# Attention stage of a four-stage sequence kernel: projections of eight heads at once, one ring of seven PSUM banks, three tiles a head, a new order

**Profile.** The page is one execution under the profiler, slowest core; times in us unless marked ns, Lnnn a source line. Parts: engine busy times, 40 slices in busy tenths (PEclk is TensorE's granted clock), DMA queues, the critical chain, the costliest instruction groups (busy, mean ns, idle before and its releaser), DMA issues. The chain is left out here.

```text
span 1558.7 us, 31096 instructions
## 1 busy us (share of the span) xinstructions
PE 1450.6 (93%) x10256; PEld 1053.1 (68%) x10256; DVE 1098.7 (70%) x2693; ACT 800.4 (51%) x2367; POOL 751.5 (48%) x1035
## 2 busy tenths in 40 slices
PE   3689999999999999999999999987998999988996
PEld 2358777777787777877877778775554545555675
DVE  5579889789898897898988988964544444445345
ACT  1547667758666677576766775743110233331121
POOL 0536675675666756757667567545001012223232
PEclk8889999999999999999999999999999777698999
DMA  1221130112211302122113021110211900001413
GB/s 44 75 67 28 48 74 22 54 41 55 54 28 48 74 22 54 33 62 54 29 47 74 22 54 33 28 20 1 88 31 42 363 1 1 1 1 38 143 52 115
DMA packets 128653, 82.67 MB, mean 53 GB/s; under 512 B 92304, under 2 KB 110992, under 8 KB 128368
## 3 DMA queue, kind: packets, MB, share of 16 engines
q1 hardware_dynamic: 125152, 73.46, 17.2%
q0 software_dynamic: 2256, 6.18, 1.1%
q10 hardware_dynamic: 1088, 1.05, 0.2%
HBM read 62.90 MB, written 17.74 MB: 52 GB/s over the span
## 5 line engine op out<-in xcount | busy, mean ns | idle before, releaser
L903 DVE SCALAR_TENSOR_TENSOR dr_acc<-dr_pp,dr_wh,dr_acc 128x509 f32<-128x509 f32 (+2 forms) x384 | 277.8, 744 | 67.2 <-ACT dr_acc L763 61.3
L1122 PE MATMUL dr_pp<-xnT,dr_wh 128*128 128x512 f32 x512 | 241.2, 605 | 10.7 <-DMA dr_wh<-in_w_head 5.4
L718 POOL TENSOR_TENSOR dr_ds<-dr_dl,dr_hs 128x512 f32<-128x512 f32 x48 | 50.6, 1054 | 228.4 <-ACT dr_dl L866 228.4
L1122 PEld LDWEIGHTS dr_pp<-xnT,dr_wh 128*128 128x128 f32 x512 | 93.8, 193 | 94.3 <-issue 76.1
L763 ACT ACTIVATE dr_acc<-dr_pp,dr_wh 128x512 f32<-128x512 f32 x128 | 86.4, 691 | 105.7 <-PE dr_pp L1122 101.7
L1277 PE MATMUL dr_pp<-dr_wo,xn 128*128 128x256 f32 x512 | 121.3, 380 | 4.1 <-issue 4.1
L1154 PE MATMUL dr_pp<-dr_wh,xnT 128*128 128x256 f32 x512 | 121.6, 387 | 0.0
L1277 PEld LDWEIGHTS dr_pp<-dr_wo,xn 128*128 128x128 f32 x512 | 93.4, 190 | 21.3 <-issue 11.4
L1154 PEld LDWEIGHTS dr_pp<-dr_wh,xnT 128*128 128x128 f32 x512 | 97.5, 195 | 13.6 <-issue 1.0
L1947 POOL TENSOR_SCALAR_AFFINE_SELECT at_pT<-at_pT 128x128 f32<-128x128 f32 x128 | 36.1, 292 | 143.3 <-ACT at_pT L2094 142.3
L730 POOL TENSOR_TENSOR xn<-xn,dr_zs 128x512 f32<-128x512 f32 x64 | 81.6, 1274 | 44.6 <-DVE xn L1097 44.6
(11 more groups left out here) (291 smaller groups left out, 3621.8 us busy)
## 6 DMA issues: line engine op xcount, KB each, us to landing
dr_rows<-gt_rows SPq DMA_DIRECT2D x64, 256.0 KB, 3.8
dr_wh<-in_w_head SPq DMA_DIRECT2D x16, 776.0 KB, 5.9
ex_w<-in_moe SPq DMA_DIRECT2D x18, 608.0 KB, 13.1
dr_wo<-in_w_out SPq DMA_DIRECT2D x16, 256.0 KB, 2.8
dr_sorted_x<-ex_zero SPq DMA_DIRECT2D x1, 3999.0 KB, 29.9
so_xt<-dr_sorted_x SPq DMA_DIRECT2D x3, 1032.0 KB, 10.2
m_w<-in_moe SPq DMA_DIRECT2D x8, 384.0 KB, 3.0
dr_blocks_l<-dr_nl SPq DMA_DIRECT2D x128, 16.0 KB, 1.7
```

What stands on the lines that cost most here:

```text
L903: ins = dve.scalar_tensor_tensor(acc[q][:, back:], flat(ps)[:, 0:S - back], wh[at.ps][:, col:col + 1], acc[q][:, back:], ALU.mult, ALU.add)
L1122: mm = pe.matmul(flat(ps), wh[at.ps][:, w0:w0 + P], k.xnT[:, kt, b * S:(b + 1) * S], start=(kt == 0), stop=(kt == KT - 1))
```

**Starting point.**

| | before |
|---|---|
| median of three runs | 1561.65 us |
| profiled execution, its own time | 1560.53 us |
| its span | 1558.7 us |
| TensorE busy | 1450.6 us (93%) |
| VectorE busy | 1098.7 us (70%) |
| ScalarE busy | 800.4 us (51%) |
| GpSimd busy | 751.5 us (48%) |
| mean granted TensorE clock | 0.952 |

**Computes.**

```python
    qkv = x @ w_attn                                   # x: layer norm of the stage's input
    q, k, v = jnp.split(qkv, 3, axis=2)                # each to 16 heads of 16 channels
    att = jnp.einsum('bhqd,bhkd->bhqk', q, k) * (1.0 / math.sqrt(HD))
    att = jnp.where(causal[None, None], att, -jnp.inf)
    att = jax.nn.softmax(att, axis=-1)
    y = jnp.einsum('bhqk,bhkd->bhqd', att, v)
    return y.transpose(0, 2, 1, 3).reshape(Bc, Tc, Dc) @ w_proj   # added to the residual
```

**Patch.** One projection now gives eight heads, two to each 32 partitions, and two copies scale it by masks that keep the even or the odd heads, so that groups are (eight heads, sequence, parity). All products except the one that gathers the output take banks from one ring of seven. The two short tiles of a head (of 256 and 128 columns) share a bank, with one signal for both. The value products move in between the scores of the first step; the projections stand one to a step, after the second batch; the products with the values stand behind the whole of a step's scores and weights, with the turn of the maxima after the first four of them.

```diff
-NQ = AH // QUAD
+OCT = 2 * QUAD
+NO = AH // OCT
 SLOT = P // QUAD
-MROW = AD
-GROUPS = [(Q, b) for Q in range(NQ) for b in range(B)]
+MROW = (AD, 0)
+GROUPS = [(o, b, e) for o in range(NO) for b in range(B) for e in range(2)]
 NG = len(GROUPS)
 NUNIT = CH * QUAD
-QK_COLS = KT * NQ * 2 * P
+QK_COLS = KT * NO * 2 * P
 AW_COLS = QK_COLS + KT * D
-
-
-BATCH = 4
-NBATCH = NUNIT // BATCH
-UNITS_S = [(qt, r) for qt in reversed(range(CH)) for r in range(QUAD)]
-UNITS_W = [(kb, r) for kb in range(CH) for r in range(QUAD)]
+M_QSCALE, M_KMULT, M_KADD = S, S + 2, S + 4
+S_TILES = ((3,), (2,), (1, 0))
+W_TILES = ((0,), (1,), (2, 3))
+NTILES_G = len(S_TILES) * QUAD
 STEPS = NG + 2
+FILL0 = {0: [("v", 0, 0)], 1: [("v", 1, 0)], 2: [("v", 2, 0), ("v", 3, 0)]}
 
 
 def attn_order():
 
-    order = [("v", j, 0) for j in range(NT // 2)]
-    order += [("proj", which, (0, b)) for b in range(B) for which in "qk"]
+    def proj_in(step):
+        o, b = divmod(step // 2 + 1, B)
+        return [("proj", "qk"[step % 2], (o, b))] if o < NO else []
+
+    order = [("proj", which, (0, 0)) for which in "qk"]
     for step in range(STEPS):
-        for k in range(NBATCH + 2):
-            for i in range(BATCH):
-                if step < NG and k < NBATCH:
-                    order.append(("s", step, BATCH * k + i))
-                if 1 <= step <= NG and 1 <= k <= NBATCH:
-                    order.append(("w", step - 1, BATCH * (k - 1) + (i + 2) % BATCH))
-            if k == 0 and step >= 2:
+        scores, weights = step < NG, 1 <= step <= NG
+        for t in range(len(S_TILES)):
+            for i in range(QUAD):
+                if scores:
+                    order.append(("s", step, (t, i)))
+                if weights:
+                    order.append(("w", step - 1, (t, (i + 2) % QUAD)))
+            if step == 0:
+                order += FILL0[t]
+            if t == 0 and step >= 2:
                 order.append(("yb", step - 2, 0))
-            if step == NG and k == 2:
+            if t == 1:
+                order += proj_in(step)
+            if step == NG and t == 1:
                 order += [("yt", 0, kt) for kt in range(KT)]
-            if step == NG and k == 4:
-                order += [("pr", 0, j) for j in range(2)]
-            if k == NBATCH and step < NG:
-                order.append(("mt", step, 0))
-            if 1 <= step <= NG and k in (3, 5):
-                if k == NBATCH + 1 and step // 2 + 1 < NQ:
-                    order += [("proj", which, (step // 2 + 1, step % 2)) for which in "qk"]
-                order += [("pv", step - 1, BATCH * (k - 3) + i) for i in range(2 * BATCH)]
-        if step == 0:
-            order += [("proj", which, (1, 0)) for which in "qk"]
+        if weights:
+            order += [("pv", step - 1, (0, r)) for r in range(QUAD)]
+        if scores:
+            order.append(("mt", step, 0))
+        if step == NG:
+            order += [("pr", 0, j) for j in range(2)]
+        if weights:
+            order += [("pv", step - 1, (kb, r)) for kb in range(1, CH) for r in range(QUAD)]
         if step == NG + 1:
             order += [("yt", 1, kt) for kt in range(KT)] + [("pr", 1, j) for j in range(2)]
     return order
...
-RING = 5
-RING_AT = {what: j for j, what in enumerate(w for w in ATTN_ORDER if w[0] in ("s", "w"))}
-RING_OF = {j: what for what, j in RING_AT.items()}
+RING = 7
+BANK_AT = {what: j for j, what in enumerate(w for w in ATTN_ORDER if w[0] != "pv")}
+BANK_OF = {j: what for what, j in BANK_AT.items()}
...
+        def bank_of(*what):
+            return ps_u[BANK_AT[what] % RING]
...
+        def parts(tiles, t, size):
+
+            out, at = [], 0
+            for x in tiles[t]:
+                out.append((x, at, size(x)))
+                at += size(x)
+            return out
+
+        def s_parts(t):
+            return parts(S_TILES, t, lambda qt: (qt + 1) * P)
+
+        def w_parts(t):
+            return parts(W_TILES, t, lambda kb: S - kb * P)
+
+        W_OF = {kb: (t, at) for t in range(len(W_TILES)) for kb, at, _ in w_parts(t)}
...
-
-            def select(g, i):
-                u = W_AT[g, i]
+            pool.memset(ex.zero[:, 0:D], 0.0).then_inc(ex.s_zero, 1)
+            pool.memset(ex.zero[:, D + 1:], NOBODY).then_inc(ex.s_zero, 1)
+            pool.tensor_copy(ex.zero[:, D:D + 1], k.c(C_SPARE, 1)).then_inc(ex.s_zero, 1)
+
+            def select(g, at):
+
+                u = W_AT[g, at]
                 pool.wait_ge(s_exp, u + 1)
-                blk = pT[u % NPT][:, 0:P]
-                pool.affine_select(blk, blk, [[1, P]], ALU.is_ge, 0.0, base=0,
-                                   channel_multiplier=-1).then_inc(s_sel, 1)
-
-            for _, g, i in W_SEQ:
-                select(g, i)
+                blocks = w_parts(at[0])
+                for kb, first, _ in blocks:
+                    blk = pT[u % NPT][:, first:first + P]
+                    ins = pool.affine_select(blk, blk, [[1, P]], ALU.is_ge, 0.0, base=0, channel_multiplier=-1)
+                ins.then_inc(s_sel, 1)
+
+            for kind, g, at in ATTN_ORDER:
+                if kind == "w":
+                    select(g, at)
...
             def bank_free(*what):
-                j = MISC[what]
-                if j >= 2:
-                    pe.wait_ge(s_free[j % 2], j // 2)
-                return ps_m[j % 2]
-
-            def unit_free(*what):
-
-                j = RING_AT[what]
+                j = BANK_AT[what]
                 if j >= RING:
-                    kind, g, i = RING_OF[j - RING]
-                    if kind == "s":
-                        pe.wait_ge(s_max, NUNIT * g + i + 1)
+                    before = BANK_OF[j - RING]
+                    if before[0] == "s":
+                        pe.wait_ge(s_max, S_AT[before[1:]] + 1)
+                    elif before[0] == "w":
+                        pe.wait_ge(s_exp, W_AT[before[1:]] + 1)
                     else:
-                        pe.wait_ge(s_exp, W_AT[g, i] + 1)
+                        used(pe, *before)
                 return ps_u[j % RING]
...
             def proj(which, at):
-                Q, b = at
+                o, b = at
+                if BANK_AT["proj", which, at] == 0:
+                    pe.wait_ge(s_w, 16)
                 ps = bank_free("proj", which, at)
                 for kt in range(KT):
-                    w0 = wcol(kt, Q, "qk".index(which))
+                    w0 = wcol(kt, o, "qk".index(which))
                     mm = pe.matmul(ps[:], w[:, w0:w0 + P], k.xnT[:, kt, b * S:(b + 1) * S], start=(kt == 0),
                                    stop=(kt == KT - 1))
                 mm.then_inc(s_full, 1)
 
-            def score(g, i):
-                Q, b = GROUPS[g]
-                qt, r = UNITS_S[i]
-                if i == 0:
+            def score(g, at):
+                o, b, e = GROUPS[g]
+                t, r = at
+                if at == (0, 0):
                     for which in "qk":
-                        used(pe, "proj", which, (Q, b))
-                ps = unit_free("s", g, i)
+                        used(pe, "proj", which, (o, b))
+                ps = bank_free("s", g, at)
                 rows = slice(SLOT * r, SLOT * (r + 1))
-                t0 = b * S + qt * P
-                pe.matmul(ps[:, 0:(qt + 1) * P], qT[Q % 2][rows, t0:t0 + P],
-                          kT[Q % 2][rows, b * S:b * S + (qt + 1) * P], start=True, stop=True).then_inc(s_score, 1)
-
-            def weight(g, i):
-                Q, b = GROUPS[g]
-                kb, r = UNITS_W[i]
+                for qt, first, n in s_parts(t):
+                    t0 = b * S + qt * P
+                    mm = pe.matmul(ps[:, first:first + n], qT[e][rows, t0:t0 + P], kT[e][rows, b * S:b * S + n],
+                                   start=True, stop=True)
+                mm.then_inc(s_score, 1)
+
+            def weight(g, at):
+                o, b, e = GROUPS[g]
+                t, r = at
                 used(pe, "mt", g, 0)
-                ps = unit_free("w", g, i)
+                ps = bank_free("w", g, at)
                 rows = slice(SLOT * r, SLOT * (r + 1))
-                t0 = b * S + kb * P
-                pe.matmul(ps[:, 0:S - kb * P], kT[Q % 2][rows, t0:t0 + P], qA[g % 2][rows, kb * P:],
-                          start=True, stop=True).then_inc(s_wt, 1)
-
-            def pv(g, i):
-                Q, b = GROUPS[g]
-                kb, r = UNITS_W[i]
-                u = W_AT[g, i]
-                if i == 0:
+                for kb, first, n in w_parts(t):
+                    t0 = b * S + kb * P
+                    mm = pe.matmul(ps[:, first:first + n], kT[e][rows, t0:t0 + P], qA[g % 2][rows, kb * P:],
+                                   start=True, stop=True)
+                mm.then_inc(s_wt, 1)
+
+            def pv(g, at):
+                o, b, e = GROUPS[g]
+                kb, r = at
+                t, first = W_OF[kb]
+                u = W_AT[g, (t, r)]
```

(181 more changed lines are left out.)

17 lines of the change are left out of this document (6 added, 11 removed).

**Estimate beforehand.** It took TensorE's round trip over VectorE or ScalarE through five banks, with other products in the same queue, as the bound. Steps 35 us, head 12 and tail 2 made -49 us: 1513 us, range 1493 to 1541.

**After the run.** Run time went down by 3.6%.

The changed kernel takes 1502.34 us (median of four runs, 1495.08 to 1502.91) against 1562.7 us before in the same comparison: ratio 0.9637, 95% interval 0.9597 to 0.9677, 60 us faster. The profiled executions have spans of 1501.0 and 1558.7 us.

| stretch | before, us | after, us | difference |
|---|---|---|---|
| up to the first product of the stage | 1203.01 | 1203.73 | +0.7 |
| head, to the first turn of the maxima | 26.66 | 20.12 | -6.5 |
| seven steps, turn to turn | 145.64 | 91.89 | -53.7 |
| tail, to the first product of the norm | 24.37 | 24.26 | -0.1 |
| the stages behind | 159.0 | 161.0 | +2.0 |

A forecast was written before the change was run, and what follows sets the result against it.

The forecast's parts named there:

- What bounds a step: In the attention, the round trip of TensorE, VectorE or ScalarE and back through five banks bounds a 22.63 us step.
- Half of the projections: In the attention, half of the 64 projection matmuls go, about 15 us of TensorE time during which VectorE starves.
- The step of 16 us: Attention steps fall from about 21 us to 16 (14.5 at best, 17 with slow TensorE); seven lose 35 us.
- The head, 12 us shorter: Start of the attention stage, from the values to the second step, loses about 12 us.
- The tail, 2 us shorter: End of the attention stage loses about 2 us.
- The other side: Attention's one ring delays projections and turns; at the lower clock a step takes 24.5 us, 1574 in all; chance 0.03.

**Why the prediction was right, and which of its steps missed.**

The forecast was 1513 us, 49 us less, in a range of 1493 to 1541; measured were 1502.34 us, 60 us less. Direction and range held, and so did the reading that projections and a small ring of banks held up TensorE's queue, and the size of the head. Two sizes did not, the step's and the tail's, and the risen clock, which makes most of the largest part of the gain, was hardly in the sum. That the sum still came within 11 us owes something to luck: its head and its steps both count the projections ahead of the second step, 5.3 us before.

**The main cause of the outcome.** The seven steps between the first and the last turn of the maxima fell from 145.64 to 91.89 us, 53.7 of the 57.7 us by which the profiled executions differ. Taken back one at a time from the changed kernel, the order of the steps costs 22.2 us of these, two banks fewer 13.3, twice the projections 8.6 and four tiles a head 6.3: together 50.4, though parts taken back singly need not add up. Put into the old kernel by itself, the order gives 21.9 us. About 3 us of the order's part only move between the head and the steps, with a projection, which leaves 19 either way. So the order is the largest part, and it works mostly through TensorE's clock. The old order ran most of its steps at a granted clock of 0.67 to 0.80, with stretches at the lower level (1.2 GHz) in the second half of the score and weight batches and the value products behind them; the changed kernel ran every step at 1.00 (2.4 GHz). In one execution with the old order and everything else changed, two steps of the same work ran alike for 9.1 us; then the clock fell in one, which took 17.45 us at a mean of 0.80, and stayed up in the other, which took 14.78. The new order takes 14.42 for that step. That is one pair of steps: four such steps at 0.80 give an estimated 10.7 of the 19 us to the clock. The last step, 18.2 us at 0.73 for 11.44 in the new order, has no such counterpart; in the old kernel a step without projections took 14.63 us in the old order and 13.82 in the new, both at 1.00.

The Trainium skill's page "TensorE: Matmul & The Clock Gate", section "What's actually happening", says that a throttled clock is the default and that activity releases it. The traces agree in part: with idle products between the score and weight products of the old kernel the clock went from about 0.73 to 1.00 in six steps, but in the first step with them it stood at 0.50 for 30.7 us, while TensorE counted as busy throughout.

**What bounds a step.** The prediction named the round trip from TensorE over VectorE or ScalarE through five banks, with other products in the same queue. With the changed kernel's ring cut from seven banks to five the seven steps took 13.3 us more, and a step without projections took 13.16 us for 11.44 at an equal clock, 1.00.

**Half of the projections.** They were put at about 15 us of TensorE time. With each projection made twice the seven steps took 8.6 us more, 1.7 us per projection, and the head 4.1 us more, together 12.7; the kernel took 9.3 us more, by a distance that is uncertain by some 4 us. The mechanism was right, the size somewhat high, since at the higher clock 4 extra matmuls cost only 1.7 us.

**The step of 16 us.** This is the term that was mis-sized: forecast 7 x 5 = 35 us, measured 53.7 from turn to turn, or 48.2 from the first scores of the second step to the eighth turn (139.5 to 91.4). The parts named (VectorE's work, a start, the turn, the value products) came to 14.5 us at best, and 1.5 us were added for a slow TensorE; a start, a turn and the value products were put at 1.2, 1 and 2 us, for which no row was named; after the change the turn took 0.63 us and the value products 2.57. Measured were 13.8 and 14.4 us with a projection and 11.4 without, with 8.7 to 10.2 us of VectorE. The sum had no term for a clock that rises, and kept an allowance for a low one, though the step before that ran at 1.00 took 14.63 us where the others took 21 to 22; and it took VectorE's 10.3 us for every step, where only steps that copy keys have 10.2 and the others 8.7 to 8.8.

**The head, 12 us shorter.** The prediction took it from the values to the second step. From the stage's first product to the first scores of the second step it went from 32.8 to 20.7 us, 12.1 us shorter, so this term held. Up to the first turn it is 6.5 us; the rest lies between that turn and the second step, where eight matmuls of projections took 5.32 us before and none stands now, and turn-to-turn steps count it as theirs. The values are not all hidden beneath the scores: the first scores came 11.5 us sooner after the stage's first product (6.5 us for 18.1), but from them to the first turn it took 13.6 us for 8.6, as 32 matmuls of values and 4 of a projection stand between. At most 1.2 us more went with VectorE's first copy of keys, which was ready to start at 1207.40 us and started at 1208.59, after GpSimd had cleared the buffer of the values, which the copy itself does not need.

**The tail, 2 us shorter.** Measured: 0.1 us. The last sixteen matmuls of the output projection took 5.38 us against 3.69 before, as the clock stood at 0.50 for 3.4 us there; before, the whole tail ran at 1.00.

**The other side.** The prediction's strongest way to a loss was that projections and turns would wait for older banks in the one shared ring, with the lower clock throughout and a step of 24.5 us. The opposite came: steps of 11.4 to 14.4 us, all at 1.00, and with the shared ring cut to five banks still no more than 17.1.

**A reading that fell.** The most striking difference of the traces is VectorE's wait between two steps, 10.1 us before and 3.3 after. With the old order put back it was 8.6 us ahead of the one step with a projection that ran at a clock of 1.00, yet that step was only 0.4 us longer. VectorE's idle time in that step is nearly the same, 4.7 us (14.78 less 10.06 of work) and 4.2 with the new order (14.42 less 10.22): under the old order most of it stands in one piece, under the new one more of it inside a step.

What stays open: why the clock falls under the one order and not under the other was not tried beyond the idle products, and those left it open. The move of the value projections beneath the first scores was not taken back by itself.

**What to carry to other kernels.**

Compare equal steps of one trace at both levels of the granted clock before reading a wait as the cause: the one step of the old kernel that ran at 1.00 was, its missing projections allowed for, about 3.4 us shorter than the step ahead of it at 0.75. An order of work can be worth more by the clock it keeps than by the waits it removes, while idle products put there for that end cost more than they gave (1614 us for 1559). And a long gap on one engine need not be on the path: put it back by itself and see whether the step grows by it.

**What was not expected of the hardware.**

- TensorE counted as busy 21.84 of 22.12 us in a step of the old kernel, with a granted clock of 0.72; the busy share says nothing of the level. The sixteen matmuls of eight value products took 3.21 us at the lower and 1.86 us at the higher level.
- An idle product of 128 x 128 by 256 columns between products of 32 rows overlapped neither neighbour by more than 0.07 us and held TensorE for 0.63 us; with twelve of them the step was 26.6 us at a clock of 1.00, longer than the 22 us at 0.72. The Trainium skill's page "TensorEngine Tiling (Array Packing)", section "Key Properties", says that a change of the tiling mode drains TensorE; the timeline fits that, with the next pair starting only 0.63 us after the idle product does, though it does not tell a drain from the product's own time.
